# A two-layer image and text network on one core: the first layer's softmax division on GpSimd instead of VectorE

## The chip, the cores and the metric

The kernel runs on one core of a Trainium2 chip. Its time is the device time of one execution in microseconds (us); the median of several runs counts, less is better.

## What is computed

64 images are cut into patches and projected to 65 tokens of width 128; 77 text tokens are added, which makes T = 142 tokens per image. The first layer adds two things to them: an attention with 8 query heads over 2 key heads ("a" in the kernel), and a block that holds a second attention of 8 heads ("b") and a mixture of eight experts. The second layer has a gated attention without a softmax and a lookup of experts with splines. The change touches only the two softmaxes of the first layer:

```python
# attention a, for each image
scores = jnp.einsum('bhqd,bhkd->bhqk', q, k) * HD ** (-0.5)
scores = jnp.where(mask, scores, -jnp.inf)
attn_w = jax.nn.softmax(scores.astype(jnp.float32), axis=-1)
attn_out = jnp.einsum('bhqk,bhkd->bhqd', attn_w, v)
# attention b
scores = jnp.einsum('bqhd,bkhd->bhqk', q, k) / jnp.sqrt(jnp.float32(HD))
attn = jax.nn.softmax(scores, axis=-1)
o = jnp.einsum('bhqk,bkhd->bqhd', attn, v).reshape(b, s, d) @ Wo + bo
```

## The kernel before

The program is a row of phases with a barrier between them: the patch tokens, both attentions of the first layer (function `layer0`), the routing and the experts of the first layer, then the same kinds of phases for the second layer, and the final gather. The change lies in `layer0` alone. It is written engine by engine: each engine has its own program, and semaphores order them. An engine executes its program strictly in the order in which it is written.

`layer0` works on four images at a time ("lanes" l = 0 to 3), in two pairs, FIRST = (0, 1) and SECOND = (2, 3). While one pair goes through generator `second` (output of attention a, layer norm, attention b, output of b), the other goes through generator `first` (layer norm, latent projections, rotary parts, attention a). I call such a piece a half-step; `in_turns` (L94) writes 16 steps of two half-steps. Each `yield` in a generator gives a rank, and `merge` (L99) lays the pieces of both generators in the order of these ranks, on every engine by itself. So the order on each engine is fixed by the numbers behind `yield`. 31 half-steps have both generators; the first holds only `first`, the last only `second`.

One attention has 8 x 142 score rows for an image. They are laid in two halves a = 0, 1, each of 5 chunks (NCH) of up to 114 rows (CR) by 142 keys. So a half-step has four attention stages, in the order b0, a0, b1, a1, and each stage does this for its two lanes:

1. TensorE writes scores into PSUM (`scores`, L686; for a it adds a mask, L690).
2. VectorE takes the negative row maximum (`score_max`, L455); for a it multiplies it by the row's factor rq (L544).
3. ScalarE writes the exponentials into tile P and their sums into rsum (L631 for a, L665 for b): 5 instructions for a lane, each with the read of its sum behind it.
4. VectorE takes the reciprocal of the 114 x 5 sums (L462) and multiplies the 114 x 710 tile P by them (L464): function `rows_over_sums`.
5. TensorE transposes P in two halves of 71 keys (`transposes_P`, L697): first half for both lanes, then second half for both lanes.
6. ScalarE copies the first half from PSUM to PT, VectorE the second (both L470, `keep_PT`). The second half of a lane can be transposed only when its first half is copied, as both use the same PSUM.

The next stage's scores are issued on TensorE ahead of this stage's transposes. On ScalarE, a stage's exponentials stand behind the copies of the stage before. On VectorE, the maxima of the next stage (L455) stand behind the multiplications of this one, and ahead of the copies of the second halves.

GpSimd has small work in this phase: the powers -0.5 of the norms (function `power`, a scaling L383 and a power L385 each), among them those of rq for half 0 and half 1 of attention a; the block-diagonal queries of b (L411, the largest, 128 x 1136); a bias (L418); and the last scaling of the layer norm (L426, L430).

Of the kernel before, what the change touches and what calls it, by code (L numbers as in the profile page):

```python
# [27 lines left out]
ALU = mybir.AluOpType  # L28
# [13 lines left out]
CR = 114  # L42
# [194 lines left out]
def layer0(net):  # L237
# [8 lines left out]
    with ExitStack() as ctx:  # L246
# [58 lines left out]
        def s(name):  # L305
            return sem("l0_" + name)
# [5 lines left out]
        def need(eng, it, l, *names):  # L312

            for n in names:
                eng.wait_ge(s(n), LL * it + l + 1)
# [49 lines left out]
        @block.gpsimd  # L365
        def _(pool):
            gp = nc.gpsimd
            gp.memset(neg_half[:], -0.5).then_inc(s("neg_half_ready"), 1)
            gp.memset(q[:, :, G * T:], 0.0).then_inc(s("pad_ready"), 1)
            gp.memset(qsq[:, :, G * T:], 0.0).then_inc(s("pad_ready"), 1)  # L370
            gp.memset(qbd[:, :, H * T:], 0.0).then_inc(s("pad_ready"), 1)
            for l in range(LL):
                gp.memset(v2[:, l], 0.0).then_inc(s("pad_ready"), 1)
            pool.wait_ge(s("neg_half_ready"), 1)
            pool.wait_ge(consts_loaded, 16 * len(L0_CONSTS))
            pool.wait_ge(s("bo2_ready"), 1)

            def power(it, l, src, dst, n, before, after, scale, eps):

                rows = src.shape[0]  # L380
                need(pool, it, l, before)
                settle(pool)
                gp.tensor_scalar(dst, src, scale, eps, ALU.mult, ALU.add).then_inc(s(after + "_sum"), 1)  # L383
                need(pool, it, l, after + "_sum")
                gp.tensor_tensor(dst, dst, neg_half[:rows, :n], ALU.pow).then_inc(s(after), 1)  # L385

            def first(it, lanes):
                yield 1
                for l in lanes:
                    power(it, l, mv[:, l, :, 1], rstd[:, l], 2, "ln_a", "rstd_a", 1.0, EPS_LN)  # L390
                yield 7
                for l in lanes:
                    power(it, l, cms[:, l].rearrange("p a b -> p (a b)"), crs[:, l].rearrange("p a b -> p (a b)"), 4, "cms", "crs", 1.0, EPS_RMS)
                yield 16
                for l in lanes:
                    power(it, l, kss[:, l], krs[:, l], 4, "kss", "krs", 1.0 / HD, EPS_RMS)
                for a in range(2):
                    yield 21 + 3 * a
                    for l in lanes:

                        power(it, l, rq[:, l, :, a], rq[:, l, :, a], 5, "qss", f"rq_{a}", 1.0, HD * EPS_RMS)

            def second(it, lanes):
                yield 3
                for l in lanes:
                    power(it, l, mv[:, l, :, 1], rstd[:, l], 2, "ln_b", "rstd_b", 1.0, EPS_LN)

                yield 17
                for l in lanes:
                    need(pool, it, l, "q2T")  # L410
                    gp.tensor_tensor(qbd[:, l, :H * T].rearrange("p (h n) -> p h n", h=H),  # L411
                                     q2T[:, l].unsqueeze(1).broadcast_to([D, H, T]),
                                     consts["hmask"][:].unsqueeze(2).broadcast_to([D, H, T]), ALU.mult).then_inc(s("qbd"), 1)
                yield 13
                for l in lanes:

                    need(pool, it, l, "xn_b")
                    gp.tensor_tensor(xmb[:, l], xn[:, l], bo2[:].unsqueeze(1).broadcast_to([TH, 2, D]), ALU.add).then_inc(s("xmb"), 1)  # L418
                yield 43
                for l in lanes:  # L420
                    power(it, l, mv[:, l, :, 1], rstd[:, l], 2, "ln_c", "rstd_c", 1.0, EPS_LN)
                yield 45
                for l in lanes:
                    need(pool, it, l, "zn")
                    pool.wait_ge(t_stored[l], 16 * it + 16)
                    gp.tensor_tensor(t[:, l], z[:, l], consts["lng"][:].unsqueeze(1).broadcast_to([TH, 2, D]), ALU.mult).then_inc(s("t_scaled"), 1)  # L426
                yield 45
                for l in lanes:
                    need(pool, it, l, "t_scaled")
                    gp.tensor_tensor(t[:, l], t[:, l], consts["lnb"][:].unsqueeze(1).broadcast_to([TH, 2, D]), ALU.add).then_inc(s("t_ready"), 1)  # L430

            in_turns(pool, STEPS, first, second)
# [26 lines left out]
        def rows_over_sums(it, l, tag, a):  # L459

            need(nc.vector, it, l, f"exp_{tag}{a}")
            nc.vector.reciprocal(rsum[:, l, a], rsum[:, l, a]).then_inc(s(f"rsum_{tag}{a}"), 1)  # L462
            need(nc.vector, it, l, f"rsum_{tag}{a}")
            nc.vector.tensor_tensor(P[:, l], P[:, l], rsum[:, l, a].unsqueeze(2).broadcast_to([CR, NCH, T]), ALU.mult).then_inc(s(f"P_{tag}{a}"), 1)  # L464

        def keep_PT(op, eng, it, l, tag, a, khalf, *func):

# [1689 lines left out]
```

## Time and profile before

| what | value |
|---|---|
| median of 3 runs | 5180.28 us |
| lowest and highest run | 5152.06 and 5192.75 us |
| span of the profiled execution | 5185.4 us |
| `layer0`, from the trace | from about 290 to 2564 us |
| busy share of the span: TensorE | 60% (weight loads 49%) |
| VectorE, ScalarE, GpSimd | 53%, 35%, 48% |

The profiled execution's own time is not listed apart from its span of 5185.4 us; that lies 5.1 us above the median and within the runs' spread. PE is TensorE, PEld its weight loads, DVE VectorE, ACT ScalarE, POOL GpSimd. Lnnn is a line of the kernel; l_P and the like are tiles, with the leading "l0_" shortened to "l_". "x5" counts instructions that were merged in one row. What stands in brackets is idle time of the engine ahead of the row, and who ended it.

### The profile page before, as it was taken

The page shows a single profiled execution, that of the slowest core. Times are in us where ns is not written, and L with a number is a line of the kernel's source. Part 1 is how long each engine was busy: PE and PEld are TensorE (multiplying, and loading weights), DVE is VectorE, ACT ScalarE, POOL GpSimd, SP SyncE. Part 2 cuts the span into 40 slices and gives each one's busy share as a digit, 9 for nine tenths or more (in the row PEclk, how much of TensorE's full clock was granted, in tenths as well). Part 3 has the DMA queues.
Part 4 walks back from the last instruction along what each step waited for, and adds up shares of the span by engine and source line. Part 5 has one row for each costly group of instructions (what it writes and reads, how often), then busy time and mean ns, then how long its engine had stood idle before and what let it go on. Part 6 is the DMA issues. An engine that isn't in the chain of part 4 may idle for free. (4 is left out here: it accounts for less than half of the span.)

```text
span 5185.4 us, 68563 instructions
## 1 busy us (share of the span) xinstructions
PE 3108.3 (60%) x18427; PEld 2540.4 (49%) x18427; DVE 2763.4 (53%) x8685; ACT 1806.1 (35%) x6716; POOL 2469.3 (48%) x3487
## 2 busy tenths in 40 slices
PE   5688888888888888888640945555553212122110
PEld 2367777777777777777530944444442101111110
DVE  0055555656566655565460546555656526666661
ACT  0044444444444444444320511111110035565550
POOL 0023333333333333333205047777771279999986
PEclk9877777767777777787755966666665555555555
DMA  9500000000000000000013210000001121111114
GB/s 338 132 4 7 8 8 6 7 7 8 8 7 6 6 7 8 8 7 5 12 42 103 65 32 22 22 22 22 22 21 59 55 71 43 43 52 43 43 32 110
DMA packets 238134, 197.46 MB, mean 38 GB/s; under 512 B 37789, under 2 KB 226995, under 8 KB 233290
## 3 DMA queue, kind: packets, MB, share of 16 engines
q1 hardware_dynamic: 193306, 151.93, 10.1%
q0 software_dynamic: 27296, 19.18, 1.6%
q10 hardware_dynamic: 17344, 23.63, 1.3%
q8 instruction: 144, 2.36, 0.2%
q14 instruction: 44, 0.36, 0.0%
HBM read 130.97 MB, written 65.68 MB: 38 GB/s over the span
## 5 line engine op out<-in xcount | busy, mean ns | idle before, releaser
L1465 POOL TENSOR_SCALAR f_pieces<-f_hn,f_slope,f_shift 128x128 f32<-128x128 f32 x986 | 769.6, 796 | 11.7 <-POOL f_shift L1459 7.8
L383 POOL TENSOR_SCALAR l_rstd<-l_mv 71x2 f32<-71x2 f32 x192 | 38.5, 201 | 1121.6 <-DVE l_mv L441 1116.3
L1567 DVE COPY_PREDICATED f_hs<-f_mask,f_pieces 128x512 f32<-128x512 uint8 x510 | 389.7, 764 | 274.8 <-POOL f_pieces L1465 256.7
L697 PE MATMUL l_ps<-l_c_ident,l_P 114*71 114x114 f32 x2560 | 424.6, 330 | 119.9 <-DVE l_P L464 99.0
L697 PEld LDWEIGHTS l_ps<-l_c_ident,l_P 114*71 114x71 f32 x2560 | 361.9, 187 | 181.9 <-DVE l_P L464 125.4
L1480 ACT ACTIVATE f_pieces<-f_hn,f_shift,f_slope 128x128 f32<-128x128 f32 x1054 | 422.3, 483 | 0.0
L470 ACT ACTIVATE l_PT<-l_ps 71x342 f32<-71x342 f32 (+1 forms) x512 | 178.3, 404 | 371.4 <-PE l_ps L697 370.6
L455 DVE TENSOR_REDUCE l_nb<-l_ps 114x3 f32<-114x426 f32 (+1 forms) x512 | 240.1, 519 | 117.7 <-PE l_ps L690 98.4
L686 PE MATMUL l_ps<-l_kT,l_q 64*114 64x142 f32 x1280 | 289.4, 396 | 10.3 <-DVE l_PT L470 10.2
L631 ACT ACTIVATE l_P<-l_ps,l_nb,l_rq 114x142 f32<-114x142 f32 x640 | 288.9, 477 | 16.0 <-DVE l_nb L544 16.0
L470 DVE COPY l_PT<-l_ps 71x342 f32<-71x342 f32 (+1 forms) x512 | 202.2, 443 | 163.7 <-PE l_ps L697 159.8
L1555 DVE TENSOR_SCALAR f_mask<-f_hn 128x512 uint8<-128x512 f32 x510 | 218.9, 435 | 130.0 <-ACT f_hn L1495 119.6
L1528 PE MATMUL f_h_ps<-f_xT,f_w 128*128 128x128 f32 x272 | 70.5, 441 | 362.3 <-ACT f_xT L1492 362.3
L1719 POOL DMA_INDIRECT l_y<-y,l_cols x128 | 238.9, 1867 | 72.5 <-issue 72.5
L686 PEld LDWEIGHTS l_ps<-l_kT,l_q 64*114 64x114 f32 x1280 | 248.8, 258 | 44.1 <-issue 43.6
L1514 PE MATMUL f_y_ps<-f_w,f_hs 128*128 128x128 f32 x272 | 69.6, 437 | 306.3 <-DVEq L1577 306.3
L1879 ACT ACTIVATE l_xrT<-l_ps 128x142 f32<-128x142 f32 x64 | 18.5, 290 | 666.0 <-PE l_ps L1908 665.9
L1528 PEld LDWEIGHTS f_h_ps<-f_xT,f_w 128*128 128x128 f32 x272 | 60.5, 327 | 376.0 <-ACT f_xT L1492 376.0
L464 DVE TENSOR_TENSOR l_P<-l_P,l_rsum 114x710 f32<-114x710 f32 x256 | 230.1, 899 | 8.7
L665 ACT ACTIVATE l_P<-l_ps,l_nb 114x142 f32<-114x142 f32 x640 | 231.2, 394 | 7.6 <-DVE l_nb L455 7.3
L1514 PEld LDWEIGHTS f_y_ps<-f_w,f_hs 128*128 128x128 f32 x272 | 60.6, 328 | 315.3 <-issue 315.3
L686 PE MATMUL l_ps<-l_k2T,l_qbd 128*114 128x142 f32 x1280 | 192.3, 309 | 5.5 <-POOL l_qbd L411 3.2
(261 smaller groups left out, 8475.8 us busy)
## 6 DMA issues: line engine op xcount, KB each, us to landing
pt_x<-in_x SPq DMA_DIRECT2D x24, 1568.0 KB
f_w<-in_f_w SPq DMA_DIRECT2D x136, 144.5 KB
sorted<-pt_zeros ACTq DMA_DIRECT2D x13, 1024.0 KB
l_h<-h SPq DMA_DIRECT2D x128, 71.0 KB
f_x<-sorted SPq DMA_DIRECT2D x34, 256.0 KB
y<-f_y SPq DMA_DIRECT2D x34, 256.0 KB
f_x<-sorted SPq DMA_DIRECT2D x80, 64.0 KB
y<-f_y SPq DMA_DIRECT2D x80, 64.0 KB
```

The source lines that it names most:

```text
L455: ins = nc.vector.tensor_reduce(nb[:, l, a, c0:c0 + n], ps[l][:CR, bank, :n * T].rearrange("p (i k) -> p i k", k=T), AX.X, ALU.max, negate ...
L464: nc.vector.tensor_tensor(P[:, l], P[:, l], rsum[:, l, a].unsqueeze(2).broadcast_to([CR, NCH, T]), ALU.mult).then_inc(s(f"P_{tag}{a}"), 1)
L470: ins = op(PT[:, l, khalf, RW * a + CR * c0:RW * a + CR * (c0 + n)], ps[l][:TH, bank, :CR * n], *func)
L631: ins = a_(P[:, l, c0 + i], ps[l][:CR, bank, T * i:T * i + T], ACT.Exp, bias=nb[:, l, a, c0 + i:c0 + i + 1], scale=rq[:, l, c0 + i, a:a + ...
L665: ins = a_(P[:, l, c0 + i], ps[l][:CR, bank, T * i:T * i + T], ACT.Exp, bias=nb[:, l, a, c0 + i:c0 + i + 1], accum_out=rsum[:, l, a, c0 + ...
L686: ins = mm(ps[l][:CR, bank, T * i:T * i + T], queries(c0 + i), keys, start=(i == 0 or not masked), stop=not masked, skip_group_check=masked)
L697: ins = tr(ps[l][:TH, bank, CR * i:CR * i + CR], P[:, l, c0 + i, TH * khalf:TH * khalf + TH], ident[:CR, :CR])
L1465: make_pieces(lambda dst, src, a, b: gp.tensor_scalar(dst, src, a, b, ALU.mult, ALU.add), i, j, range(OF_ACT, GB * GRID), "pool_pieces")
L1480: make_pieces(lambda dst, src, a, b: a_(dst, src, ACT.Identity, scale=a, bias=b), i, j, which, done)
L1555: v_.tensor_scalar(mask[:, q, g - 1], hn[:, j], g / GRID, None, ALU.is_ge).then_inc(s("masked"), 1)
L1567: ins = v_.copy_predicated(hs[:, j], mask[:, q, g - 1], pieces[:, q, g - 1])
L1719: gp.indirect_dma_start(y[:, l, u], None, io["y0"], bass.IndirectOffsetOnAxis(cols[:, l, u:u + 1], 0)).then_inc(gathered[l], 16)
```

## The change

The multiplication is taken out of VectorE's `rows_over_sums`, which keeps the reciprocal, and is issued by GpSimd in a new function `scale_rows` that waits for the reciprocal. Its ranks on GpSimd, 22 and 32 for b and 27 and 37 for a, are close to those of the piece on VectorE (22, 32 and 26, 36). Tile, shapes and semaphore P, for which TensorE waits, stay the same. Four multiplications for each of 64 images move: 256 instructions. In the changed kernel the lines behind L387 stand 5 to 13 lines further down.

```diff
+            def scale_rows(it, l, tag, a):
+                need(pool, it, l, f"rsum_{tag}{a}")
+                gp.tensor_tensor(P[:, l], P[:, l], rsum[:, l, a].unsqueeze(2).broadcast_to([CR, NCH, T]), ALU.mult).then_inc(s(f"P_{tag}{a}"), 1)
...
             def first(it, lanes):
...
+                for a in range(2):
+                    yield 27 + 10 * a
+                    for l in lanes:
+                        scale_rows(it, l, "a", a)
...
             def second(it, lanes):
...
+                for a in range(2):
+                    yield 22 + 10 * a
+                    for l in lanes:
+                        scale_rows(it, l, "b", a)
...
             nc.vector.reciprocal(rsum[:, l, a], rsum[:, l, a]).then_inc(s(f"rsum_{tag}{a}"), 1)
-            need(nc.vector, it, l, f"rsum_{tag}{a}")
-            nc.vector.tensor_tensor(P[:, l], P[:, l], rsum[:, l, a].unsqueeze(2).broadcast_to([CR, NCH, T]), ALU.mult).then_inc(s(f"P_{tag}{a}"), 1)
```

What it moves on GpSimd, in a half-step from the bias to the next layer norm. Before, the powers of rq for half 0 (both lanes) and half 1 (both lanes) follow each other:

```order
L383 TENSOR_SCALAR l_rq<-l_rq 114x5 [waits l0_qss]
L385 TENSOR_TENSOR l_rq<-l_rq,l_neg_half 114x5 [waits l0_rq_0_sum]
L383 TENSOR_SCALAR l_rq<-l_rq 114x5 [waits l0_qss]
L385 TENSOR_TENSOR l_rq<-l_rq,l_neg_half 114x5 [waits l0_rq_0_sum]
L383 TENSOR_SCALAR l_rq<-l_rq 114x5 [waits l0_qss]
L385 TENSOR_TENSOR l_rq<-l_rq,l_neg_half 114x5 [waits l0_rq_1_sum]
L383 TENSOR_SCALAR l_rq<-l_rq 114x5 [waits l0_qss]
L385 TENSOR_TENSOR l_rq<-l_rq,l_neg_half 114x5 [waits l0_rq_1_sum]
```

In the changed kernel the multiplications of stage b0 stand between them, and those of a0 behind them (b1 and a1 follow, two each):

```order
L383 TENSOR_SCALAR l_rq<-l_rq 114x5 [waits l0_qss]
L385 TENSOR_TENSOR l_rq<-l_rq,l_neg_half 114x5 [waits l0_rq_0_sum]
L383 TENSOR_SCALAR l_rq<-l_rq 114x5 [waits l0_qss]
L385 TENSOR_TENSOR l_rq<-l_rq,l_neg_half 114x5 [waits l0_rq_0_sum]
L390 TENSOR_TENSOR l_P<-l_P,l_rsum 114x710 [waits l0_rsum_b0] x2
L383 TENSOR_SCALAR l_rq<-l_rq 114x5 [waits l0_qss]
L385 TENSOR_TENSOR l_rq<-l_rq,l_neg_half 114x5 [waits l0_rq_1_sum]
L383 TENSOR_SCALAR l_rq<-l_rq 114x5 [waits l0_qss]
L385 TENSOR_TENSOR l_rq<-l_rq,l_neg_half 114x5 [waits l0_rq_1_sum]
L390 TENSOR_TENSOR l_P<-l_P,l_rsum 114x710 [waits l0_rsum_a0] x2
```

So the powers of rq for half 0 are ahead of the multiplications of b0, and those for half 1 wait behind them.

On VectorE, from the exponentials of stage a0 to the copy of its second half. Before:

```order
L462 RECIPROCAL l_rsum<-l_rsum 114x5 [waits l0_exp_a0]
L464 TENSOR_TENSOR l_P<-l_P,l_rsum 114x710 [waits l0_rsum_a0]
L462 RECIPROCAL l_rsum<-l_rsum 114x5 [waits l0_exp_a0]
L464 TENSOR_TENSOR l_P<-l_P,l_rsum 114x710 [waits l0_rsum_a0]
L455 TENSOR_REDUCE l_nb<-l_ps 114x3 [waits l0_s_done_b1]
L455 TENSOR_REDUCE l_nb<-l_ps 114x2
L455 TENSOR_REDUCE l_nb<-l_ps 114x3 [waits l0_s_done_b1]
L455 TENSOR_REDUCE l_nb<-l_ps 114x2
L470 COPY l_PT<-l_ps 71x342 [waits l0_pt_done_a01]
```

In the changed kernel:

```order
L475 RECIPROCAL l_rsum<-l_rsum 114x5 [waits l0_exp_a0] x2
L468 TENSOR_REDUCE l_nb<-l_ps 114x3 [waits l0_s_done_b1]
L468 TENSOR_REDUCE l_nb<-l_ps 114x2
L468 TENSOR_REDUCE l_nb<-l_ps 114x3 [waits l0_s_done_b1]
L468 TENSOR_REDUCE l_nb<-l_ps 114x2
L481 COPY l_PT<-l_ps 71x342 [waits l0_pt_done_a01]
```

The maxima of b1 and the copies behind them follow the two reciprocals directly.

## Rows read from the trace of the kernel before

**Rows 1.** Windows, `layer0`: stretch, length, busy time of PE, PEld, DVE, ACT, POOL, granted clock, DMA.
```profile
290.00:2564.00 2274.00, 1982.32 (x13152) 1664.01 (x13156) 1336.86 (x3845) 1041.40 (x4500) 767.83 (x1124) 0.75 0.02 7
```
**Rows 2.** The page's costliest groups: busy, mean ns, idle time ahead and what ended it.
```profile
L697 PE MATMUL l_ps<-l_c_ident,l_P 114*71 114x114 f32 x2560 | 424.6, 330 | 119.9 <-DVE l_P L464 99.0
```
**Rows 3.** Timeline, stage a0 of the half-step at 1027 us: start, duration, instruction.
```profile
1076.31 1.20 PE L697 MATMUL l_ps<-l_c_ident,l_P 114*71 114x114 f32 x10 [1.24 <-DVE l_P L464]
1077.81 0.71 PE L697 MATMUL l_ps<-l_c_ident,l_P 114*71 114x114 f32 x5 [0.30 <-ACT l_PT L470]
1078.86 2.68 PE L686 MATMUL l_ps<-l_kT,l_q 64*114 64x142 f32 x10 [0.34 <-DVE l_PT L470]
...
1075.13 0.19 DVE L462 RECIPROCAL l_rsum<-l_rsum 114x5 f32<-114x5 f32 x1 [1.13 <-ACT l_P L631]
...
1076.17 1.82 DVE L455 TENSOR_REDUCE l_nb<-l_ps 114x3 f32<-114x426 f32 x4
1077.91 1.52 DVE L470 COPY l_PT<-l_ps 71x342 f32<-71x342 f32 x4
```
**Rows 4.** Timeline, stage a1 of the same half-step.
```profile
1094.06 1.20 PE L697 MATMUL l_ps<-l_c_ident,l_P 114*71 114x114 f32 x10 [1.54 <-DVE l_P L464]
1095.55 0.98 PE L697 MATMUL l_ps<-l_c_ident,l_P 114*71 114x114 f32 x5 [0.30 <-ACT l_PT L470]
...
1093.11 0.90 DVE L464 TENSOR_TENSOR l_P<-l_P,l_rsum 114x710 f32<-114x710 f32 x1
```
**Rows 5.** Groups by form, GpSimd, whole span: busy, mean ns, idle ahead.
```profile
L411 POOL TENSOR_TENSOR l_qbd<-l_q2T,l_c_hmask 128x1136 f32<-128x1136 f32 x64 | 131.9, 2082 | 41.1 <-ACT l_q2T L653 41.1
...
L426 POOL TENSOR_TENSOR l_t<-l_z,l_c_lng 71x256 f32<-71x256 f32 x64 | 46.2, 723 | 13.4 <-DVE l_z L447 13.4
```
**Rows 6.** Timeline: GpSimd waiting for VectorE, and TensorE waiting for GpSimd.
```profile
1029.36 0.93 DVE L447 TENSOR_SCALAR l_z<-l_z,l_mv,l_rstd 71x128 f32<-71x128 f32 x2 [0.68 <-POOL l_rstd L385]
...
1030.36 0.73 POOL L426 TENSOR_TENSOR l_t<-l_z,l_c_lng 71x256 f32<-71x256 f32 x1 [0.42 <-DVE l_z L447]
...
1197.85 4.12 POOL L411 TENSOR_TENSOR l_qbd<-l_q2T,l_c_hmask 128x1136 f32<-128x1136 f32 x2
...
1202.11 1.07 PE L686 MATMUL l_ps<-l_k2T,l_qbd 128*114 128x142 f32 x7 [0.17 <-POOL l_qbd L411]
```
**Rows 7.** Timeline, stage b0 of the half-step of Rows 3.
```profile
1061.04 0.20 POOL L383 TENSOR_SCALAR l_rq<-l_rq 114x5 f32<-114x5 f32 x1 [3.60 <-DVE l_rq L538]
...
1062.58 0.49 POOL L383 TENSOR_SCALAR l_rq<-l_rq 114x5 f32<-114x5 f32 x1
1063.15 1.17 POOL L385 TENSOR_TENSOR l_rq<-l_rq,l_neg_half 114x5 f32<-114x5 f32 x1
...
1062.11 0.90 DVE L464 TENSOR_TENSOR l_P<-l_P,l_rsum 114x710 f32<-114x710 f32 x1
...
1067.76 4.12 PE L697 MATMUL l_ps<-l_c_ident,l_P 114*71 114x114 f32 x20
```
**Rows 8.** Timeline, stages a0, b1, a1: the first (365 us) and last of 14 such half-steps.
```profile
364.99 1.14 PE L697 MATMUL l_ps<-l_c_ident,l_P 114*71 114x114 f32 x10
...
2509.03 1.20 PE L697 MATMUL l_ps<-l_c_ident,l_P 114*71 114x114 f32 x10 [0.81 <-DVE l_P L464]
2510.53 0.71 PE L697 MATMUL l_ps<-l_c_ident,l_P 114*71 114x114 f32 x5 [0.30 <-ACT l_PT L470]
...
2515.12 1.14 PE L697 MATMUL l_ps<-l_c_ident,l_P 114*71 114x114 f32 x10
...
2522.80 3.24 PE L697 MATMUL l_ps<-l_c_ident,l_P 114*71 114x114 f32 x15 [1.54 <-DVE l_P L464]
...
2514.31 0.90 DVE L464 TENSOR_TENSOR l_P<-l_P,l_rsum 114x710 f32<-114x710 f32 x1
```
**Rows 9.** Windows, scores of a1 in the half-steps of Rows 3 and Rows 8; columns as Rows 1.
```profile
1079.00:1085.60 6.60, 6.60 (x25) 5.38 (x26) 3.65 (x9) 2.33 (x14) 0.00 (x0) 0.50 0.00 0
...
2511.50:2515.20 3.70, 3.62 (x25) 3.04 (x26) 2.82 (x7) 2.55 (x15) 0.00 (x0) 1.00 0.02 4
```

## The prediction

> **What bounds the kernel now.** I read the windows by phase first. The change lies in `layer0`, which takes 2274 us; there TensorE is busy for 1982 us, 87%, VectorE for 1337 us, 59%, GpSimd for 768 us, 34%, and the granted clock of TensorE is 0.75 in the mean, a mixture of its two levels, 1.2 and 2.4 GHz [rows 1]. TensorE works in a fixed order, so what delays it delays the phase. VectorE and GpSimd are far from full, so the removed 256 x 0.90 us = 230 us of VectorE [rows 4] are no gain by themselves: only what TensorE waits for counts.
>
> So the page's groups come second. TensorE's transposes of P (L697) have 119.9 us of idle time ahead of them, and 99.0 us of it are ended by the very multiplication that moves [rows 2]. A slower multiplication lengthens these waits, a faster one shortens them. Third comes the timeline of one half-step, to see in which stages that is so. In stage a0 VectorE had waited 1.13 us for ScalarE when it took the second lane's reciprocal, so it is not late; behind it TensorE, idle for 1.24 us, starts at 1076.31 [rows 3]. In a1 the idle time is 1.54 us [rows 4]. In b0 the product of the first lane is there at 1062.11 + 0.90 = 1063.01, and TensorE comes for it at 1067.76, as it is busy with the scores of a0: 4.75 us of slack [rows 7]. So the a stages are exposed and the b stages covered.
>
> **Price of one multiplication on GpSimd.** The nearest rows are products with a broadcast operand: 1136 elements a partition in 2082 ns, 256 in 723 ns [rows 5]. A line through both has 1.545 ns an element and 328 ns fixed; for 710 elements that is 1.42 us, against 0.90 us now. The trace has no 114 x 710 product on GpSimd. In proportion to the larger row it would be 1.30 us, to the smaller 2.01 us; these are my ends. I take 1.42, since the larger row has the same inner length of 142 and the same kind of broadcast.
>
> Waits change too. GpSimd started 1030.36 - (1029.36 + 0.93) = 0.07 us behind VectorE, and TensorE 1202.11 - (1197.85 + 4.12) = 0.14 us behind GpSimd [rows 6]. From the end of the reciprocal to TensorE's start it is now 1076.31 - (1075.13 + 0.19) = 0.99 us [rows 3]; it becomes 0.07 + 1.42 + 0.14 = 1.63. Each exposed product is 0.64 us later; with the ends, 0.52 and 1.23 us. The two lanes don't add up: VectorE waited 1.13 us between the first lane's product and the second's reciprocal [rows 3], so up to 0.90 + 1.13 = 2.03 us the first product is done before the second can start.
>
> The Trainium skill, "GPSIMD Engine Reference", section "Performance versus the Vector engine", puts a two-input product of GpSimd at 1.96 times that of VectorE. An estimate by that page is 0.90 x 1.96 = 1.76 us, and the sum below would be 68 us instead of 40. The measured 2.08 us for 1136 elements speak for the smaller price here.
>
> **Stage a0.** All that TensorE does behind the second lane's product shifts by 0.64, but not all of that reaches the scores of a1. They started at 1078.86, 0.34 us late, since VectorE's copy started only at 1077.91, when the maxima of b1 ended (1076.17 + 1.82 = 1077.99), although TensorE had been done at 1076.31 + 1.20 = 1077.51 [rows 3]. In the changed kernel these maxima follow the reciprocals directly and end a microsecond sooner. The copy can start at 1077.51 + 0.64 + 0.06 = 1078.21, 0.30 us later than now; TensorE's last transposes end at 1077.81 + 0.71 + 0.64 = 1079.16, also 0.30 beyond 1078.86. So a0 costs 0.30 us. The exponentials of b1, which on ScalarE stand behind its copy of the second lane's first half, shift by the full 0.64.
>
> **Stage a1.** Nothing is given back here: the copies wait for TensorE. It costs 0.64 us.
>
> **Stage b1.** There are two kinds of half-steps, counted stage by stage through the timeline. In 17 of 31 the scores of a1 run at a granted clock of 0.50 and take 6.6 us, in 14 at 1.00 and 3.7 us [rows 9]. In the first kind b1 has 2.9 us more of slack than in the second, and nothing is lost. In the second kind the second lane's product is done at 2514.31 + 0.90 = 2515.21 and its transposes start in the middle of a row of ten, at about 2515.12 + 0.57 = 2515.69 [rows 8]: 0.43 us of slack beside the usual 0.05. There the product is later by 0.64 (exponentials) + 0.64 (itself) = 1.28, TensorE by 0.30: 1.28 - 0.30 - 0.43 = 0.55 us lost.
>
> **Stage b0.** On GpSimd the two powers of rq for half 0 stand ahead. The second ends at 1063.15 + 1.17 = 1064.32. The multiplications then end at about 1065.8 and 1067.2, and TensorE can have them 0.14 us later. It comes for the first at 1067.76 and for the second five of its twenty transposes later, at 1067.76 + 4.12 / 4 = 1068.79 [rows 7]: 1.8 and 1.4 us of slack are left; I put 1 us in all for half-steps with less. This cover is the scores of a0. If they ran at 2.4 GHz, 2.9 us shorter as those of a1 in the second kind, 1.1 to 1.5 us would be lost in each such half-step. Behind the multiplications of b0 the powers of rq for half 1 are queued, two products or 2.8 us later; VectorE wants them only for the maxima of a1, two stages on. Behind those of a1 stands the next layer norm, which needs TensorE's output of the same stage first. No DMA moves.
>
> **A lock that could hurt.** The power's scaling took 0.49 us while VectorE's multiplication ran, and 0.20 alone [rows 7]. The changed kernel has that the other way round: VectorE's small product of maximum and rq (L544) can meet a GpSimd multiplication. The Trainium skill, "SBUF — State Buffer", section "Who interferes with whom", says that a VectorE instruction with two SBUF inputs and a GpSimd instruction that reads SBUF block each other for the whole instruction; the trace agrees with 0.49 against 0.20 us. The price is up to 1.42 us on VectorE in stages b0 and b1, but ScalarE's copies stand ahead of the exponentials that need it, so I put zero.
>
> **Sum.** 17 half-steps at 0.30 + 0.64 = 0.94 make 16.0 us; 14 at 0.94 + 0.55 = 1.49 make 20.9 us; the first and last half-step, with four uncovered stages, 4 x 0.64 = 2.6 us; b0 1 us: 40 us in all. This leaves the clock as it is. In the half-step with fast scores TensorE had idled for 0.81 us in a0 [rows 8], in the one with slow scores for 1.24 us [rows 3]; both become 0.64 us longer, so more of the scores of a1 may find the lower level. From the end of a0 to the end of a1 it takes 1096.53 - 1078.52 = 18.0 us in the slow kind [rows 3, 4] and 2526.04 - 2511.24 = 14.8 us in the fast [rows 8]. Each conversion so costs 3.2 us and saves the 0.55 of b1: 2.65 us. All 14 would be 37 us. Which of them fall no row shows, so I take half, 7 conversions, 19 us. Together 59 us on the profiled 5185.4 us: 5244. That execution lies 5 us above the median, so 5239 us, 1.1% slower.
>
> **Rivals.**
> - The clock gives it back (not slower). Place: scores of a1 in the 17 slow half-steps. If the later start put them at 2.4 GHz, each would save 2.65 us; from 15 of 17 on the loss of 40 us is gone, and the time is about 5180. For it: the clock changes with small shifts. Against: TensorE's gap ahead of them gets longer, and the half-step with the longer gap had the lower level.
> - VectorE was the bound (faster). Place: the copy in a0 that waits 0.34 us for the maxima, and all waits of L697 for the product. If the product came no later than now, 31 x 0.34 = 11 us would be gained, 5169 us; if all of the 99 us went, 5081. It decides at a product of 0.99 - 0.21 = 0.78 us on GpSimd, below my lower end of 1.30, so little speaks for it.
> - GpSimd is dear (2.0 us). Then a0 costs 0.89, a1 1.23, b1 of the fast kind 1.23 x 2 - 0.89 - 0.43 = 1.14: 17 x 2.12 + 14 x 3.26 + 5 = 87 us, and with queueing in b0 and conversions up to 120: 5270 to 5300.
>
> **How the numbers follow.** I give my forecast (5210 to 5268) 0.68, no change through the clock 0.16, faster 0.06, dear 0.10. A measurement tells about 1% from no change, 52 us; the bounds are 5128 and 5232. Of the forecast's 0.68 about 0.41 lie above 5232, as the clock's share decides; with the dear case slower is 0.51. Same is the other 0.27, the 0.16 and 0.02 of the faster case: 0.45. Faster by over 1% is 0.04. The range goes from 5188, the cheapest sum (0.52 us a product, no conversion: 17 x 0.70 + 14 x 1.14 + 2 = 30 us, so 5210) less part of the runs' spread, to 5292 for most of the dear case.
>
> **What would show it.** Right: TensorE's idle time ahead of L697 grows from 120 to some 170 us or more, now ended by GpSimd; the multiplication takes about 1.42 us there; VectorE in `layer0` falls by 230 us without a gain; and more than 17 scores of a1 run at 0.50. Wrong: a multiplication above 1.7 or below 1.2 us; b0's transposes waiting for GpSimd; a phase that grows while these waits don't; or fewer slow scores of a1.

## The result and the profile after

The changed kernel takes 5200.18 us in the median of 14 runs (5181.9 to 5234.71), the kernel before 5180.28 (14 runs beside them, 5152.04 to 5226.83): a ratio of 1.0051, with a 95% interval of 1.0027 to 1.0076 (the two medians alone give 1.0038). It is slower, by half a per cent, where 1.1% was forecast. The profiled execution has a span of 5199.0 us.

The page's groups of the changed kernel (L708 is what was L697, L390 is the moved product), and the window of the same stretch as in [rows 1]:

```profile
L390 POOL TENSOR_TENSOR l_P<-l_P,l_rsum 114x710 f32<-114x710 f32 x256 | 349.6, 1371 | 517.0 <-DVE l_rsum L475 517.0
L708 PE MATMUL l_ps<-l_c_ident,l_P 114*71 114x114 f32 x2560 | 452.6, 346 | 144.5 <-POOL l_P L390 131.5
```
```profile
290.00:2564.00 2274.00, 1970.36 (x13095) 1645.30 (x13096) 1134.61 (x3574) 1038.21 (x4464) 1095.44 (x1377) 0.76 0.02 7
```

A product takes 1.371 us on GpSimd, and TensorE's idle time ahead of the transposes rose from 119.9 us [rows 2] to 144.5, 131.5 of it now ended by GpSimd. The prediction named 170 us or more as a sign that it was right, a growth of 50; it was 25. VectorE is relieved of 202 us in this window, where 230 were expected, and GpSimd has 328 us more. The granted clock is 0.76 as it was 0.75.

The timeline of stage a0 and the start of a1 in one half-step of the changed kernel, the counterpart of [rows 3, 4]:

```profile
1073.63 0.19 DVE L475 RECIPROCAL l_rsum<-l_rsum 114x5 f32<-114x5 f32 x1 [2.06 <-ACT l_P L642]
1073.74 1.79 DVE L468 TENSOR_REDUCE l_nb<-l_ps 114x3 f32<-114x426 f32 x4
...
1073.90 1.37 POOL L390 TENSOR_TENSOR l_P<-l_P,l_rsum 114x710 f32<-114x710 f32 x1 [0.88 <-DVE l_rsum L475]
...
1075.33 1.20 PE L708 MATMUL l_ps<-l_c_ident,l_P 114*71 114x114 f32 x10 [1.54 <-POOL l_P L390]
...
1076.56 0.81 DVE L481 COPY l_PT<-l_ps 71x342 f32<-71x342 f32 x2 [1.03 <-PE l_ps L708]
...
1077.54 2.71 PE L697 MATMUL l_ps<-l_kT,l_q 64*114 64x142 f32 x10
...
1091.04 0.71 PE L708 MATMUL l_ps<-l_c_ident,l_P 114*71 114x114 f32 x5 [0.60 <-POOL l_P L390]
1093.29 1.20 PE L708 MATMUL l_ps<-l_c_ident,l_P 114*71 114x114 f32 x10 [1.54 <-POOL l_P L390]
```

From the end of the reciprocal (1073.82) to TensorE's start it is 1.51 us, before 0.99. VectorE's maxima end at 1075.53, so its copy now waits 1.03 us for TensorE and not for the maxima. The scores of a1 start 3.72 us behind the reciprocal's end, before 3.54 [rows 3]. In a1 the first lane's product has become a wait as well (0.60 here; in 28 of 31 half-steps, before in 15).

Stage b0 on GpSimd, and TensorE's start there, the counterpart of [rows 7]:

```profile
1062.53 0.20 POOL L383 TENSOR_SCALAR l_rq<-l_rq 114x5 f32<-114x5 f32 x1
1062.81 1.17 POOL L385 TENSOR_TENSOR l_rq<-l_rq,l_neg_half 114x5 f32<-114x5 f32 x1
1063.95 2.70 POOL L390 TENSOR_TENSOR l_P<-l_P,l_rsum 114x710 f32<-114x710 f32 x2
```
```profile
1066.26 4.12 PE L708 MATMUL l_ps<-l_c_ident,l_P 114*71 114x114 f32 x20
```

The products queue behind the powers of rq, as forecast, and are still done before TensorE comes: by 1065.3 and 1066.65, with the second needed at about 1067.3.

In these stages the change does in the main what was foreseen. But the time doesn't lie where the forecast put it. I cut each half-step in two: the attention part, from the first transposes of b0 to the last of a1, and the rest, from there to the next b0. In the mean over 31 and 30 of them the attention part went from 27.26 to 29.58 us, which is 72 us in all, and the rest from 44.35 to 42.42 us, which gives back 58 us; the 14 us that are left are the difference of the two spans, 5199.0 and 5185.4. Windows of two half-steps of the changed kernel (attention part, rest, attention part, rest; columns as [rows 1], the granted clock third from the end):

```profile
1066.30:1096.00 29.70, 25.10 (x190) 21.28 (x189) 11.82 (x33) 18.52 (x78) 11.29 (x11) 0.73 0.00 1
1096.00:1141.80 45.80, 41.61 (x230) 34.37 (x229) 24.31 (x81) 14.33 (x64) 24.95 (x36) 0.69 0.04 11
1141.80:1172.20 30.40, 25.80 (x190) 21.91 (x189) 11.72 (x33) 18.52 (x78) 9.85 (x9) 0.72 0.00 1
1172.20:1210.80 38.60, 32.79 (x229) 26.67 (x228) 24.08 (x81) 14.56 (x64) 24.29 (x35) 0.90 0.04 12
```

and of the kernel before (the same four parts, from two half-steps):

```profile
1285.20:1310.70 25.50, 21.68 (x190) 18.68 (x190) 16.82 (x39) 18.29 (x78) 0.39 (x1) 0.83 0.00 1
1310.70:1357.00 46.30, 41.00 (x230) 34.55 (x229) 25.38 (x83) 14.52 (x64) 24.34 (x36) 0.72 0.03 10
1143.10:1172.10 29.00, 24.77 (x190) 21.24 (x190) 16.97 (x39) 18.41 (x78) 0.00 (x0) 0.74 0.00 1
1172.10:1210.80 38.70, 33.80 (x229) 27.52 (x228) 25.82 (x83) 14.69 (x64) 23.16 (x34) 0.85 0.04 12
```

The two windows of the kernel before show what a rest's length goes with: the same instructions took 46.30 us at a granted clock of 0.72 and 38.70 us at 0.85. Over all half-steps the rests of both kernels take the same few lengths: 38 to 39 us at 0.85 to 0.90, some 41 at 0.80 to 0.84, 43 at 0.74, 45 to 47 at 0.68 to 0.73, and 49 to 50 at 0.67 or 0.68. None is new; the changed kernel has the short ones more often: 13 of 30 rests are below 40 us, before 5 of 30.

The place of the short rests is not arbitrary. In 13 of the 30 the loop of `in_turns` (L94) goes on to its next iteration, and there TensorE stands still ahead of its first instruction of the iteration, for 1.04 to 3.01 us before and 1.05 to 2.34 us in the changed kernel. The trace shows nothing that it waits for ("issue"). One such pause before, and the one in the window at 1096.00 above:

```profile
1100.08 5.95 PE L790 MATMUL l_ps<-l_PT,l_v 71*64 71x284 f32 x32 [1.84 <-issue]
```
```profile
1098.86 5.95 PE L801 MATMUL l_ps<-l_PT,l_v 71*64 71x284 f32 x32 [1.15 <-issue]
```

None of the short rests, of either kernel, is among these 13. Their mean went from 46.42 to 45.66 us, that of the 17 others from 42.77 to 39.94, which is 48 of the 58 us.

### The profile page after: what moved, and what is told of

It reads as the page before. It is cut to its first block and busy times, and to the rows that moved or that the text cites. A ratio compares the mean times of both kernels' runs of the same rounds, so it can differ in the third digit from the quotient of the medians.

```text
span 5199.0 us, 68563 instructions
## 1 busy us (share of the span) xinstructions
PE 3105.1 (60%) x18427; PEld 2528.8 (49%) x18427; DVE 2565.3 (49%) x8429; ACT 1811.3 (35%) x6716; POOL 2803.4 (54%) x3743
## 5 line engine op out<-in xcount | busy, mean ns | idle before, releaser
L390 POOL TENSOR_TENSOR l_P<-l_P,l_rsum 114x710 f32<-114x710 f32 x256 | 349.6, 1371 | 517.0 <-DVE l_rsum L475 517.0
L708 PE MATMUL l_ps<-l_c_ident,l_P 114*71 114x114 f32 x2560 | 452.6, 346 | 144.5 <-POOL l_P L390 131.5
L708 PEld LDWEIGHTS l_ps<-l_c_ident,l_P 114*71 114x71 f32 x2560 | 383.4, 197 | 215.1 <-POOL l_P L390 162.4
L697 PE MATMUL l_ps<-l_kT,l_q 64*114 64x142 f32 x1280 | 305.2, 412 | 0.0
L697 PEld LDWEIGHTS l_ps<-l_kT,l_q 64*114 64x114 f32 x1280 | 262.8, 271 | 36.5 <-issue 35.9
L697 PE MATMUL l_ps<-l_k2T,l_qbd 128*114 128x142 f32 x1280 | 184.4, 300 | 12.3 <-POOL l_qbd L420 6.9
## 6 DMA issues: line engine op xcount, KB each, us to landing
f_w<-in_f_w SPq DMA_DIRECT2D x136, 144.5 KB
```

The lines of the kernel that those rows point to most:

```text
L390: gp.tensor_tensor(P[:, l], P[:, l], rsum[:, l, a].unsqueeze(2).broadcast_to([CR, NCH, T]), ALU.mult).then_inc(s(f"P_{tag}{a}"), 1)
L697: ins = mm(ps[l][:CR, bank, T * i:T * i + T], queries(c0 + i), keys, start=(i == 0 or not masked), stop=not masked, skip_group_check=masked)
L708: ins = tr(ps[l][:TH, bank, CR * i:CR * i + CR], P[:, l, c0 + i, TH * khalf:TH * khalf + TH], ident[:CR, :CR])
```

## The experiments

My theory after the result: the late product delays the attention part, and TensorE's clock, granted higher in the rest, gives part of it back. The rival: the rest is shorter because VectorE is relieved there. The table has what the profiles showed; "a1 low" counts the 31 half-steps in which the scores of a1 ran at the lower level (taking over 5 us), "short" the rests below 40 us. The ratio is against the kernel before on the same chip. Attention part, rest and the two counts come from one profiled execution of each kernel, whose own time lies up to 37 us from the median (e8).

| kernel | median us | ratio, interval | attention part | rest | a1 low | short rests |
|---|---|---|---|---|---|---|
| before | 5180.28 | 1 | 27.26 | 44.35 | 17 | 5 |
| changed | 5200.18 | 1.0051, 1.0027 to 1.0076 | 29.58 | 42.42 | 26 | 13 |
| e1 only a on GpSimd | 5198.44 | 1.0027, 1.0008 to 1.0046 | 29.74 | 42.40 | 28 | 12 |
| e2 only b on GpSimd | 5191.03 | 1.0017, 0.9994 to 1.0039 | 27.14 | 44.50 | 16 | 4 |
| e3 late on VectorE | 5199.51 | 1.0022, 0.9999 to 1.0045 | 29.84 | 41.62 | 29 | 14 |
| e4 halves, two engines | 5090.87 | 0.9815, 0.9792 to 0.9838 | 25.11 | 43.38 | 7 | 6 |
| e5 later on GpSimd | 5307.47 | 1.0222, 1.0184 to 1.0260 | 31.72 | 43.01 | 19 | 7 |
| e6 before, a0 filled | 5113.71 | 0.9867, 0.9832 to 0.9901 | 24.92 | 43.75 | 0 | 5 |
| e7 halves, VectorE | 5155.10 | 0.9932, 0.9896 to 0.9967 | 26.58 | 44.69 | 16 | 3 |
| e8 halves, a0 filled | 5090.35 | 0.9824, 0.9790 to 0.9859 | 24.10 | 43.36 | 0 | 8 |
| e9 changed, a0 filled | 5127.44 | 0.9882, 0.9847 to 0.9918 | 26.37 | 43.16 | 0 | 16 |
| e10 halves, both filled | 4979.48 | 0.9601, 0.9564 to 0.9637 | 23.76 | 40.85 | 0 | 18 |
| e11 before, one execution | 5145.29 | | 26.59 | 44.12 | 12 | 7 |
| e12 changed, one execution | 5215.93 | | 29.84 | 41.74 | 28 | 14 |
| e13 only a0 on GpSimd | 5188.48 | 1.0026, 0.9996 to 1.0056 | 28.91 | 42.19 | 28 | 11 |
| e14 only a1 on GpSimd | 5170.03 | 0.9991, 0.9960 to 1.0022 | 28.40 | 42.40 | 22 | 11 |
| e15 before, both filled | 5072.34 | 0.9791, 0.9748 to 0.9833 | 24.50 | 43.80 | 0 | 4 |
| e16 changed, both filled | 5080.17 | 0.9810, 0.9763 to 0.9858 | 26.38 | 42.40 | 0 | 13 |

**Which products count (e1, e2).** In e1 the ranks 22 and 32 of `scale_rows` are left out and VectorE keeps the products of b; in e2 the reverse:

```diff
-                    yield 22 + 10 * a
-                    for l in lanes:
-                        scale_rows(it, l, "b", a)
...
+            if tag == "b":
+                need(nc.vector, it, l, f"rsum_{tag}{a}")
+                nc.vector.tensor_tensor(P[:, l], P[:, l], rsum[:, l, a].unsqueeze(2).broadcast_to([CR, NCH, T]), ALU.mult).then_inc(s(f"P_{tag}{a}"), 1)
```

> Only the products of attention a are on GpSimd, those of b stay on VectorE. Theory (the late product delays stages a0 and a1, and the clock of TensorE gives part of it back in the rest of the half-step): the part from the first transposes of b0 to the last of a1 takes 29.0 to 29.7 us in the mean, as in the changed kernel (29.6, before 27.3), and the time is that of the changed kernel, 5185 to 5215 us. Rival (the rest got shorter because VectorE has less to do): half of VectorE's relief is gone, so the rest of the half-step is near 43.4 us (before 44.4, changed 42.4), and the time is 5210 to 5235 us.

> Only the products of attention b are on GpSimd. Theory: b0 and b1 are covered by TensorE's scores, so the attention part stays at 27.2 to 27.8 us and the time within 0.3% of before, 5165 to 5195 us. Rival (VectorE's relief shortens the rest): the rest falls by about 1 us a half-step and the time to 5140 to 5160 us.

e1 has the attention part and the rest of the changed kernel, with half of VectorE's relief gone; e2 has those of the kernel before. So in these two parts the products of a do all of it and those of b next to nothing, and the rival, which wanted the rest to follow VectorE's relief, is wrong in both. The times fit, but can't tell e1 from e2 by themselves, as their intervals overlap.

**Lateness without GpSimd (e3).** The product stays on VectorE, with an idle one ahead of it:

```diff
+        junk = sb("junk", [CR, 3, T])
...
             need(nc.vector, it, l, f"rsum_{tag}{a}")
+            three = [CR, 3, T]
+            nc.vector.tensor_tensor(junk[:], consts["cosq"][:CR].unsqueeze(1).broadcast_to(three), consts["sinq"][:CR].unsqueeze(1).broadcast_to(three), ALU.mult)
             nc.vector.tensor_tensor(P[:, l], P[:, l], rsum[:, l, a].unsqueeze(2).broadcast_to([CR, NCH, T]), ALU.mult).then_inc(s(f"P_{tag}{a}"), 1)
```

> The products stay on VectorE, and each has an idle product of 114 x 426 elements on VectorE ahead of it, some 0.6 us, which is the lateness that GpSimd gives. Theory: the attention part grows to 29 to 30 us, and the rest shrinks through the clock of TensorE as in the changed kernel, so the time is 5185 to 5220 us. Rival (the rest shrinks since VectorE is relieved): VectorE is now fuller, the rest stays at 44.4 us or more, and the time is 5240 to 5265 us.

VectorE has more to do than before, TensorE starts 1.50 us behind the reciprocal in a0 and a1 as in the changed kernel (medians), and the attention part grows and the rest shrinks as there. The median time is that of the changed kernel too, but its interval just takes in no change, and the profiled execution was 18.6 us below the median. Its page's group:

```profile
L700 PE MATMUL l_ps<-l_c_ident,l_P 114*71 114x114 f32 x2560 | 448.6, 344 | 136.2 <-DVE l_P L467 123.6
```

TensorE idles 136.2 us here, 123.6 of them for a late product, now of VectorE. So what the change does to the two parts is done by lateness, not by the engine that multiplies.

**More lateness (e5).** The changed kernel with an idle GpSimd product of 114 x 284 (`junk`, its own semaphore) between the wait for the reciprocal and the product:

> The changed kernel with an idle product of 114 x 284 on GpSimd ahead of each product of P, some 0.85 us more of the same lateness. Theory (the clock gave back what it could in the changed kernel, as the rest cannot be shorter than about 38.5 us): the attention part grows by 1.5 to 2.2 us to 31 to 32 us, the rest stays at 41 to 43 us, and the time is 5225 to 5260 us. Rival (the half-step keeps its length of some 72 us whatever the delay, the clock always makes up for it): 5185 to 5215 us.

```profile
L712 PE MATMUL l_ps<-l_c_ident,l_P 114*71 114x114 f32 x2560 | 476.2, 357 | 180.7 <-POOL l_P L394 168.1
```

The attention part grew by 2.14 us and the rest by 0.59 over the changed kernel; the time went beyond the expected 5225 to 5260. From the reciprocal to TensorE it is now 2.37 us instead of 1.50 (medians). The first lateness of half a microsecond costs 20 us in all, these next 0.87 us 107 by the medians. Not all of that is the same lateness: of the 124 us between the two profiled executions 84 lie in the attention parts and the rests and 27.5 ahead of `layer0`'s first transposes, and in b0 and b1, too, the second lane's product now makes TensorE wait in 12 of 31 half-steps each. Still the return doesn't grow with lateness: here only 7 rests are short.

**TensorE's gap of a0 (e6, e9).** Five matrix products that nobody reads are put between the two lanes' transposes, when the second lane's exponentials are done; they go to PSUM columns 430 to 511 of that lane's bank, which no result uses. The computation is as before. e9 is the same in the changed kernel, with six:

```diff
+                        if tag == "a" and a == 0 and l == lanes[1]:
+                            need(pe, it, l, "exp_a0")
+                            for _ in range(5):
+                                mm(ps[l][:, X, 430:], ident[:], ident[:, :82], start=True, stop=True)
                         need(pe, it, l, f"P_{tag}{a}")
                         transposes_P(it, l, tag, a, 0)
```

> The kernel before, with five matrix products of 128 x 82 that nobody reads in TensorE's gap of stage a0: they wait for the second lane's exponentials and end before its product is there. Theory (the lower clock in the scores of a1 comes from that gap): scores of a1 at the lower level in at most 5 of 31 half-steps instead of 17, attention part 25.5 to 26.3 us, time 5090 to 5165 us, as the rest may lengthen. Rival (the level goes by the moment, not by the gap): 13 to 20 of 31, attention part 27.0 to 27.6 us, time 5170 to 5195 us.

> The changed kernel with six unread matrix products in TensorE's gap of a0. All scores of a1 should then run at the higher level, as in the kernel before with five of them (5114 us, attention part 24.9 us), so the two differ by the lateness of the products alone. Theory (lateness costs about 0.3 us in a0, 0.6 in a1 and up to 0.5 in b1, and the rest of the half-step has no reason of its own to be shorter): scores of a1 at the lower level in at most 3 of 31, attention part 26.0 to 26.6 us, time 5130 to 5175 us. Rival (what the changed kernel lost was the clock of these scores alone): attention part 24.9 to 25.4 us and time 5100 to 5125 us.

Stage a0 of e6 in the timeline, and the window of the scores of a1 behind it:

```profile
994.85 0.65 PE L697 MATMUL l_ps<-l_c_ident,l_P 114*71 114x114 f32 x5
995.58 1.34 PE L713 MATMUL l_ps<-l_c_ident 128*128 128x82 f32 x10
996.76 1.17 PE L697 MATMUL l_ps<-l_c_ident,l_P 114*71 114x114 f32 x10
998.23 0.71 PE L697 MATMUL l_ps<-l_c_ident,l_P 114*71 114x114 f32 x5 [0.30 <-ACT l_PT L470]
999.29 1.43 PE L686 MATMUL l_ps<-l_kT,l_q 64*114 64x142 f32 x10 [0.35 <-DVE l_PT L470]
```
```profile
999.30:1002.80 3.50, 3.50 (x24) 2.88 (x25) 2.64 (x6) 2.45 (x14) 0.00 (x0) 1.00 0.00 0
```

The ten instructions at 995.58 are the five products. The gap that was 0.8 to 1.24 us [rows 3, 8] is gone. No scores of a1 ran at the lower level in either kernel, where 17 and 26 of 31 had: the lower level there does come with the gap, and useless work in it makes the kernel before 1.3% faster. The gap's length alone does not decide: it is 1.23 us in the mean in the 17 half-steps of the kernel before with the lower level and 0.90 in the other 14, but 1.52 in e5, where only 19 have it.

e9's attention part (26.37) lies where the theory put it, 1.45 us above e6's, so the plain lateness is real. But its time, 5127.44, is below the 5130 to 5175 expected: 13.7 us above e6, where 31 x 1.45 = 45 were lost. Its rests are short again in 16 of 30. The two times differ by one thing more: the pause at the loop's next iteration (the longest of each rest) is 3.84 to 4.62 us in e9 and 1.59 to 2.94 in e6. The 13 rests with the pause are longer in e9 (48.63 against 44.38 us), the 17 others shorter (38.98 against 43.27), so the 13.7 us mix both.

**Both gaps filled (e15, e16).** The same with a and not only a0 in the condition, five products in the kernel before and six in the changed one:

> The kernel before with five unread matrix products in TensorE's gap of a0 and five in that of a1. Theory (the gap of a1 is followed by the lower level in the rest): no scores of a1 at the lower level, attention part 24.4 to 25.0 us, rest 40.5 to 42.0 us, time 5010 to 5060 us. Rival (in the split kernel the rest fell for another reason): rest 43.3 to 44.2 us, time 5090 to 5125 us.

> The changed kernel with six unread matrix products in both gaps; its partner is the kernel before with five in both. Theory (with the gaps filled the clock has less to give back, so the change costs its plain lateness, 1.2 to 1.5 us in each of 31 half-steps): 35 to 50 us above that partner, attention part 25.8 to 26.4 us. Rival (the half-step's length is set by the clock whatever the lateness): within 15 us of the partner.

```profile
L697 PE MATMUL l_ps<-l_c_ident,l_P 114*71 114x114 f32 x2560 | 375.8, 302 | 47.9 <-ACT l_PT L470 27.9
```
```profile
L708 PE MATMUL l_ps<-l_c_ident,l_P 114*71 114x114 f32 x2560 | 400.6, 313 | 90.2 <-POOL l_P L390 61.1
```

The first fence is e15, the second e16. Both theories of mine missed. In e15 the rest did not fall (43.80), so the gap of a1 is not what puts it at the lower level. And the changed kernel is 7.8 us above its partner, not 35 to 50: the attention part is 1.88 us longer (58 us in all), the rest 1.40 us shorter (42 us, of which 40 lie in the 17 rests without the pause). The return does not hang on the gaps, nor on long scores of a1, as e16 has none.

**Which lateness (e13, e14).** As e1, with only a0 or only a1 on GpSimd.

> Only the products of stage a0 are on GpSimd. Two readings of what gives time back in the rest of the half-step. G1, the later product of a1: then the rest stays at 43.8 to 44.8 us, scores of a1 at the lower level in 23 to 30 of 31, attention part 28.3 to 29.3 us, time 5200 to 5240 us. G2, the longer scores of a1 themselves: then the rest is 41.5 to 43.0 us and the time 5170 to 5205 us.

> Only the products of stage a1 are on GpSimd. G1 (the later product of a1 gives time back in the rest): attention part 27.5 to 28.2 us, rest 41.8 to 43.2 us, time 5135 to 5175 us. G2 (the longer scores of a1 do): 10 to 20 of 31 at the lower level, attention part the same, rest 43.8 to 44.8 us, time 5190 to 5215 us.

Neither reading holds alone: the rest is 42.2 and 42.4 us in both, and both times lie within their noise of the kernel before. Either lateness does it. In e14 more scores of a1 than expected were at the lower level (22), though the products of a0 are where they were before; TensorE's gap of a0 had grown with the moment, to 1.20 us in the mean from 1.08.

**Once more (e11, e12).**

> The kernel before, profiled once more. Theory: attention part 27.0 to 27.6 us, rest 44.0 to 44.8 us, as in the first profile. Rival (the shares of both parts are an accident of one execution): either is more than 0.8 us off.

> The changed kernel, profiled once more. Theory: attention part 29.3 to 29.9 us, rest 42.0 to 42.9 us, as in the first profile. Rival: either is more than 0.8 us off.

The second profile of the kernel before has 12 and not 17 half-steps with long scores of a1, so its attention part is 0.4 us below the expected range; the changed kernel has the expected attention part, but its rest is 0.3 us below the expected range. All four values lie within 0.7 us of the first pair's. The attention parts differ by 3.25 us and the rests by 2.38, in the same directions as in the first pair, and short rests are 7 and 14 of 30, again none of them among the 13 with the pause.

**An earlier product (e4, e7, e8, e10).** Since TensorE transposes the first half of the keys of both lanes ahead of the second halves, only the first half has to be early. In e4 VectorE multiplies it, and GpSimd the second half at the same time; TensorE waits for that half with the second transposes. In e7 VectorE does both, one after the other. e8 and e10 are e4 with three unread matrix products in the gap of a0, and of a0 and a1:

```diff
-                gp.tensor_tensor(P[:, l], P[:, l], rsum[:, l, a].unsqueeze(2).broadcast_to([CR, NCH, T]), ALU.mult).then_inc(s(f"P_{tag}{a}"), 1)
+                gp.tensor_tensor(P[:, l, :, TH:], P[:, l, :, TH:], rsum[:, l, a].unsqueeze(2).broadcast_to([CR, NCH, TH]), ALU.mult).then_inc(s(f"P1_{tag}{a}"), 1)
...
+            need(nc.vector, it, l, f"rsum_{tag}{a}")
+            nc.vector.tensor_tensor(P[:, l, :, :TH], P[:, l, :, :TH], rsum[:, l, a].unsqueeze(2).broadcast_to([CR, NCH, TH]), ALU.mult).then_inc(s(f"P_{tag}{a}"), 1)
...
-                        need(pe, it, l, f"PT_{tag}{a}0")
+                        need(pe, it, l, f"PT_{tag}{a}0", f"P1_{tag}{a}")
```

> VectorE multiplies the first half of the keys (114 x 355), GpSimd at the same time the second half, which TensorE transposes later. Theory: the exposed product is some 0.53 us instead of 0.90, a0 and a1 each 0.2 to 0.37 us earlier, and some scores of a1 change to the higher level of the clock: attention part 25.5 to 26.9 us; time 5120 to 5180 us, as the rest may take part of it away through the clock. Rival (what counts is VectorE's relief in the rest): the attention part stays near 27.3, the rest falls by about 0.8 us, time near 5155 us.

> VectorE multiplies both halves of the keys, one after the other with a semaphore each; nothing goes to GpSimd. Theory (what gained with the split products was the earlier first half): attention part 25.0 to 25.7 us, time 5070 to 5120 us, as with the second half on GpSimd (5091). Rival (GpSimd's part of the work is what gained): the attention part is 26.3 to 27.3 us and the time 5140 to 5185 us.

> The kernel with the split products (VectorE first half, GpSimd second), and three such unread matrix products in TensorE's gap of a0. Theory: the remaining 7 of 31 half-steps with scores of a1 at the lower level go, attention part 24.2 to 24.6 us, time 5060 to 5095 us. Rival (the level goes by the moment): still 5 or more, attention part 25.1, time 5085 to 5105 us.

> The split products with three unread matrix products in TensorE's gap of a0 and three in that of a1. Theory (a gap is followed by the lower level, so the one of a1 is followed by it in the rest): the rest falls from 43.4 to 41 to 42.5 us, time 5010 to 5075 us. Rival (the level in the rest goes by the later waits of the layer norms): the rest stays at 43.0 to 43.8 us, time 5055 to 5100 us.

Groups of e4 from 500 to 2000 us, the window of `layer0` in e10, and the start of a loop's iteration on TensorE in e8 and in e10:

```profile
L390 POOL TENSOR_TENSOR l_P<-l_P,l_rsum 114x355 f32<-114x355 f32 x173 | 186.2, 1081 | 306.5 <-DVE l_rsum L475 306.5
...
L477 DVE TENSOR_TENSOR l_P<-l_P,l_rsum 114x355 f32<-114x355 f32 x173 | 91.6, 529 | 5.9
```
```profile
285.00:2340.00 2055.00, 1804.10 (x13515) 1505.68 (x13516) 1251.27 (x3838) 1035.79 (x4498) 1029.73 (x1380) 0.85 0.02 7
```
```profile
1037.34 1.68 PE L807 MATMUL l_ps<-l_PT,l_v 71*64 71x284 f32 x6 [1.48 <-issue]
1040.12 5.00 PE L807 MATMUL l_ps<-l_PT,l_v 71*64 71x142 f32 x26 [1.10 <-issue]
```
```profile
1014.06 3.10 PE L807 MATMUL l_ps<-l_PT,l_v 71*64 71x284 f32 x32
```

The early half takes 0.529 us instead of 0.90, and e4 is 1.9% faster than the kernel before, more than either expectation had. e7 has as early a first half (TensorE starts 0.62 us behind the reciprocal in both) but gained 0.7%; its attention part and its time lie in the rival's ranges, so the theory that the early half alone gained is wrong. With the second half on VectorE the scores of a1 start 3.61 us behind that reciprocal, in e4 3.17, and 16 half-steps keep long scores of a1 against 7. So GpSimd's part does pay, when it takes the half that is needed later.

e8 has no long scores left, but its time is e4's. e10 is the fastest, 4979 us, 4.0% below the kernel before: the mean granted clock in `layer0` is 0.85 instead of 0.75 [rows 1]. Both its time and its rest, 40.85, lie a little below what was expected, but e15 shows that filling the gap of a1 doesn't do that by itself, so I don't count it as proof of that theory. The traces show where the rest fell: the pause at the loop's next iteration, 1.11 to 2.88 us in e8, is gone in all 13 rests of e10. These went from 45.61 to 40.62 us in the mean, the 17 others only from 41.64 to 41.02, so the 13 make 65 of the 75 us that the rests lost. Why the pause is gone no run shows, so the 4.0% can't be credited to the filled gaps alone.

## Why the prediction was wrong

The forecast was 5239 us, with a range of 5188 to 5292; the median is 5200. The direction held, the size was nearly three times too large. The direction was close: it hangs on what 58 us left of 72, and e13 and e14, with one of the two late stages each, can't be told from the kernel before.

- **Price of a product**: 1.42 us was forecast and 1.371 measured, the proportional end of 1.30 being too low. Behind the reciprocal TensorE starts after 1.50 us (median), where 1.63 was forecast, so the lateness is 0.51 and not 0.64 us. The product is 0.05 us of that difference; the rest is TensorE, which follows GpSimd after 0.05 us (median in a0), where 0.14 was set. The estimate by the Trainium skill, "GPSIMD Engine Reference", section "Performance versus the Vector engine", was 1.76 us; its figure is for an addition of 2048 elements. The measured ratio is 1371 / 899 = 1.53, not 1.96, and the measurement decides.
- **Stages a0 and a1**: the second lane's product is waited for in all 31 half-steps in a0, as forecast, and in 28 in a1. In the other three the attention part had a granted clock of 0.61 or 0.62, and TensorE itself came later. The scores of a1 start 0.40 us later in the mean (0.30 forecast). VectorE's copy stopped waiting for the maxima, as forecast.
- **Stages b0 and b1**: in b0 one of 31 second lanes waited for GpSimd, in b1 five, all of the fast kind, for 0.37 us each (0.55 forecast). In e2, with the products of b alone on GpSimd, no cost can be told from the noise (interval 0.9994 to 1.0039).
- **The lock**: it came. VectorE's small product of maximum and rq took 0.334 us in the mean instead of 0.165, at most 1.371; for 128 of them that is 22 us of VectorE. But ScalarE's exponentials waited 16.0 us for it in all in both kernels, so the zero in the sum was right.
- **The attention part by kind**: with short scores of a1 it went from 25.33 to 26.71 us, 1.38 against 1.49 forecast; with long ones from 28.85 to 30.13, 1.28 against 0.94. The lateness was about right in the first kind and a third of a microsecond too low in the second.
- **The clock in the scores of a1**: 17 half-steps with long scores became 26, nine conversions where 7 were forecast. Each costs the attention part some 3.4 us (30.13 - 26.71), where 2.65 were set. That the lower level comes with the gap of a0 is shown by e6 and e9.
- **The step that failed** is the first one, "what delays it delays the phase". I took the rest of the half-step as fixed, so that its change stood in the sum at nothing without a reason, and added the attention part's growth, conversions and all, to the time. The attention part grew by 72 us, more than the 59 forecast for everything; 58 of them came back in the rest, which was granted a mean clock of 0.79 instead of 0.74. That the clock could give it back stood among the rivals, but in the scores of a1, where it went the other way, and with a chance of 0.16.

What is shown: the return isn't VectorE's relief (e1, e2, e3), it needs no GpSimd (e3), it follows lateness in a0 as in a1 (e13, e14), it is there with TensorE's gaps filled (e16), and it goes with the granted clock, since the rest has the same lengths at the same clock in both kernels. Most of it lies in the 17 rests without the pause at the loop's next iteration: 48 of 58 us in the first pair of profiles, 45 of 71 in the second. What stays open is why these rests find the higher level more often when TensorE starts half a microsecond later in a0 or a1, and less often again when it starts later still (e5). No run settles that. I could not foresee it from one profile; the chance of no change should have been larger than 0.16.

## What to carry to other kernels

Where TensorE's clock moves between its levels in a loop, a term that is right for one stage need not reach the time: measure the other stages of the loop as well, and give "comes back elsewhere" a real chance. Look at what a late product is needed for first: splitting it so that only the early half is waited for, and giving the other half to an idle engine, was worth 1.9%, while moving all of it cost 0.5%. Sort the parts of a loop by their place in the program before comparing them: here the rests at the loop's next iteration behave otherwise than the others, and an edit elsewhere changed their pause (e9, e10). A short wait of TensorE can cost more than its length: 31 gaps of 1.08 us in the mean are 33 us, and unread work in them took 69 us off the median (e6).

## What the hardware showed unexpectedly

- Ten short instructions of useless matrix work in a gap of about 1 us took the lower clock level from 17 of 31 of the following stages (e6).
- TensorE stood still at the loop's next iteration for 1.0 to 3.0 us in the profiles, for up to 4.6 in e9, and not at all in e10. The trace names nothing that it waited for.
- The power's scaling on GpSimd, 0.49 us while VectorE multiplied [rows 7], is 0.20 us in the changed kernel at the same place, with VectorE's product gone. On the other side half a product on GpSimd took 1.081 us in e4, where VectorE multiplies at the same time, against 1.371 for the whole one in the changed kernel. It goes with the overlap: in the kernel before, the 62 of 128 such scalings that met a product of VectorE took 0.46 to 0.70 us and the 66 others at most 0.21, and in e4 the three half products that met none took 0.78 us, the 253 others 1.09 in the mean. It works the other way as well, as VectorE's small product in the changed kernel shows (up to 1.371 us instead of 0.165).
- `layer0`'s first transposes start at 279 to 315 us in the profiles, though nothing ahead of them differs: 292 and 283 in the two of the kernel before, 288 and 310 in those of the changed one. A part of the spread of the runs lies ahead of the change.
